# Four-layer graph network on one core: first-edge scatters split between two passes, deeper buffers, layer 1's maps and sums interleaved

### What is the reference?

```
xs_e = xs[src]; xv_e = xv[src]
out_s = (einsum('eu,uo->eo', xs_e * es[:, None], W_ss) / sqrt(64)
         + einsum('eud,ed,uo->eo', xv_e, ev, W_vv) / sqrt(3 * 32)) / sqrt(2)
out_v = ...                                    # the same kind, W_sv and W_vs
messages = concatenate([out_s, out_v]) * sigmoid(edge_scalars @ W_rad.T + b_rad)
agg = segment_sum(messages, dst, num_segments=n)
h = x + agg;  y = h @ (L_s, L_v)
...
x = layernorm(x + layer0(x));  x = layernorm(x + layer1(x))
x = layernorm(x + layer2(x));  x = layernorm(x + layer3(x))
```

### Which lines change?

- `prepare` scatters only the first 294 of the 392 columns of row numbers. They are issued straight from two tables that stay in SBUF (`first_nodes`, `row_ids`), in straight-line code, without the copies of batches. The other 98 are issued in edge layer 0, one after the four gathers of each step; every fourth step copies four columns of both tables first and waits until the earlier scatters have landed.
- x and h have four buffers in `prepare`, gathered rows four in the edge passes of layers 0, 1 and 2 (the loops are unrolled by four for that). Layer 2's gathered rows lose 64 unused columns of their buffer.
- In edge layer 1 the sums of the step before stand between the turns and the maps of a step, and ScalarE's copies are ordered likewise.

```diff
+LATE = 1
 def prepare(pr):
-        xa = [sb(f"p_xa{p}", [P, STEP]) for p in range(2)]
-        xb = [sb(f"p_xb{p}", [P, P]) for p in range(2)]
-        hs = [sb(f"p_h{p}", [P, SUB, D]) for p in range(2)]
+        xa = [sb(f"p_xa{p}", [P, STEP]) for p in range(4)]
+        xb = [sb(f"p_xb{p}", [P, P]) for p in range(4)]
+        hs = [sb(f"p_h{p}", [P, SUB, D]) for p in range(4)]
...
-            rolled(pool, T // batch, [(first_edges, 0)])
+            for k in range((SUB - LATE) * T):
+                pool.indirect_dma_start(
+                    out=pr.first, out_offset=bass.IndirectOffsetOnAxis(ap=pr.first_nodes[:, k:k + 1], axis=0),
+                    in_=pr.row_ids[:, k:k + 1], in_offset=None, bounds_check=T * STEP - 1, oob_is_err=False,
+                ).then_inc(sig[f"first_stored{k % 2}"], 16)
...
-                reach(sp, sig["h_product"], t - 1)
+                reach(sp, sig["h_product"], t - 3)
...
-                reach(dve, sig[f"h_stored{p}"], dma_count(t - 2, p, 16))
+                reach(dve, sig[f"h_stored{p}"], dma_count(t - 4, p, 16, 4))
 class EdgeCommon:
     def gather(self, pool, t, p4):
-        reach_gate(pool, sig[self.rows_read], t - 1, sig["pool_gate"])
+        reach_gate(pool, sig[self.rows_read], t - self.deep + 1, sig["pool_gate"])
+class LateFirstEdges:
+    def store(self, pool, t, p):
+        if p == 0:
+            reach_gate(pool, sig["first_stored"], 16 * LATE * t, sig["pool_gate"])
+            tiles = bass.ds(t * LATE + (SUB - LATE) * pr.T, 4 * LATE)
+            pool.tensor_copy(self.nodes[:, :], pr.first_nodes[:, tiles]).then_inc(sig["first_copied"], 2)
+            pool.tensor_copy(self.rows[:, :], pr.row_ids[:, tiles]).then_inc(sig["first_copied"], 2)
+            reach_gate(pool, sig["first_copied"], dma_count(t, p, 4, 4), sig["pool_gate"])
+        for k in range(LATE * p, LATE * (p + 1)):
+            pool.indirect_dma_start(
+                out=pr.first, out_offset=bass.IndirectOffsetOnAxis(ap=self.nodes[:, k:k + 1], axis=0),
+                in_=self.rows[:, k:k + 1], in_offset=None, bounds_check=pr.T * STEP - 1, oob_is_err=False,
+            ).then_inc(sig["first_stored"], 16)
 def edges_conv(...):
-        ec = EdgeCommon(pr, ctx, sig, [(pr.table_a, 0)], into, "messages", D + 2 * NV, banks=1)
+        ec = EdgeCommon(pr, ctx, sig, [(pr.table_a, 0)], into, "messages", D + 2 * NV * cross, banks=1, deep=4)
-            rolled(pool, T, [(lambda t, p: ec.gather(pool, t, p), 0)], 4)
+            rolled(pool, T, [(lambda t, p: ec.gather(pool, t, p), 0)] + firsts, 4)
 def edges_layer1(pr):
-            def map_step(t, p):
-                reach(pe, sig["products"], t + 1)
-                turn(t, p, 0)
+            def map_and_sum(t, p):
+                maps, summing = present(t, T), present(t - 1, T)
+                if maps:
+                    reach(pe, sig["products"], t + 1)
+                    turn(t, p, 0)
                 reach(pe, sig["scaled"], t)
+                reach(pe, sig["sel_made"], t)
                 for k in range(SUB):
-                    if k + 1 < SUB:
+                    if maps and k + 1 < SUB:
                         turn(t, p, k + 1)
-                    linear(t, p, k)
-            def sum_step(t, p):
-                reach(pe, sig["scaled"], t + 1)
-                reach(pe, sig["sel_made"], t + 1)
-                for k in range(SUB):
-                    sums(t, p, k)
-            rolled(pe, T, [(map_step, 1), (sum_step, 2), (radial, 0)])
+                    if summing:
+                        sums(t - 1, 1 - p, k)
+                    if maps:
+                        linear(t, p, k)
+            rolled(pe, T, [(map_and_sum, 1, 1), (radial, 0)])
```

More of the change, by code:

```diff
@@ L161, in prepare @@
     nc, T, pr.name = pr.nc, pr.T, "p"
-    batch = next(k for k in (7, 4, 2, 1) if T % (2 * k) == 0)
     with ExitStack() as ctx:
@@ L167, in prepare @@
         no_edge = sb("no_edge", [P, T * SUB], I32)
-        row_ids = sb("row_ids", [P, T * SUB], I32)
         tile_rows, before_last = sb("tile_rows", [T, SUB]), sb("before_last", [T, SUB])
@@ L172, in prepare @@
         later = sb("later", [T, 2, T])
-        first_idx = [sb(f"first_idx{p}", [P, batch * SUB], I32) for p in range(2)]
-        first_rows = [sb(f"first_rows{p}", [P, batch * SUB], I32) for p in range(2)]
         same = sb("same_as_previous", [P, T, SUB])
@@ L196, in _ @@
             pool.memset(no_edge[:, :], T * STEP).then_inc(sig["zeros_made"], 1)
+            pool.memset(pr.first_nodes[:, T * SUB:], 0).then_inc(sig["zeros_made"], 1)
+            pool.memset(pr.row_ids[:, T * SUB:], 0).then_inc(sig["zeros_made"], 1)
             pool.wait_ge(sig["same"], 3)
@@ L199, in _ @@
             pool.wait_ge(sig["none_stored"], 16)
[L201 to L214, removed]
-            rolled(pool, T // batch, [(first_edges, 0)])
+            for k in range((SUB - LATE) * T):
[3 more added lines that the diff above has]
+                ).then_inc(sig[f"first_stored{k % 2}"], 16)
             for p in range(2):
-                pool.wait_ge(sig[f"first_stored{p}"], 16 * batch * SUB * (T // batch // 2))
+                pool.wait_ge(sig[f"first_stored{p}"], 16 * len(range(p, (SUB - LATE) * T, 2)))
         @block.sync
@@ L226, in _ @@
             sp.dma_start(pr.attr[:, :], pr.d["node_attr"]).then_inc(sig["resident"], 16)
-            sp.dma_start(row_ids[:, :], pr.d["row_ids"]).then_inc(sig["rows_loaded"], 16)
+            sp.dma_start(pr.row_ids[:, 0:T * SUB], pr.d["row_ids"]).then_inc(sig["rows_loaded"], 16)
             sp.dma_start(tile_rows[:, :], pr.d["tile_rows"]).then_inc(sig["rows_loaded"], 16)
@@ L239, in _ @@
                     sp.dma_start(tile_masks[:, j, h, :], mask[:, j * P:(j + 1) * P + 1]).then_inc(sig["rows_stored"], 16)
-            sp.wait_ge(sig["zeros_made"], 2)
+            sp.wait_ge(sig["zeros_made"], 4)
             sp.dma_start(pr.first.rearrange("(p r) c -> p (r c)", p=P), no_edge[:, :]).then_inc(sig["none_stored"], 16)
@@ L245, in load @@
             def load(t, p):
-                reach(sp, sig["h_product"], t - 1)
+                reach(sp, sig["h_product"], t - 3)
                 sp.dma_start(xa[p][:, :], pr.d["xT_wide"][:, bass.ds(t * STEP, STEP)]).then_inc(sig[f"x_loaded{p}"], 16)
                 sp.dma_start(xb[p][:, :], pr.d["xT_narrow"][:, bass.ds(t * P, P)]).then_inc(sig[f"x_loaded{p}"], 16)
-            rolled(sp, T, [(load, 0)])
+            rolled(sp, T, [(load, 0)], 4)
             sp.wait_ge(sig["zero_rows"], 16 * len(pr.sums))
@@ L263, in product @@
             def product(t, p):
-                reach(pe, sig[f"x_loaded{p}"], dma_count(t, p, 32))
+                q = p % 2
+                reach(pe, sig[f"x_loaded{p}"], dma_count(t, p, 32, 4))
                 reach_gate(pe, sig["h_out"], t - 1, sig["pe_gate"])
                 for j in range(SUB):
-                    pe.matmul(acc_a[p][:, j, :], xa[p][:, j * P:(j + 1) * P], w[:, 0:P], start=True, stop=True)
-                pe.matmul(acc_b[p][:, 0:P], xb[p][:, :], w[:, P:2 * P], start=True, stop=True).then_inc(sig["h_product"], 1)
-            rolled(pe, T, [(product, 0)])
+                    pe.matmul(acc_a[q][:, j, :], xa[p][:, j * P:(j + 1) * P], w[:, 0:P], start=True, stop=True)
+                pe.matmul(acc_b[q][:, 0:P], xb[p][:, :], w[:, P:2 * P], start=True, stop=True).then_inc(sig["h_product"], 1)
+            rolled(pe, T, [(product, 0)], 4)
         @block.vector
@@ L305, in _ @@
             dve.wait_ge(sig["same"], 1)
-            dve.scalar_tensor_tensor(out=index[:, :, 1, :], in0=same[:, :, :], scalar=float(SCR), in1=index[:, :, 2, :],
+            dve.scalar_tensor_tensor(out=pr.first_nodes[:, 0:T * SUB].rearrange("p (t j) -> p t j", j=SUB), in0=same[:, :, :], scalar=float(SCR), in1=index[:, :, 2, :],
                                      op0=ALU.mult, op1=ALU.add).then_inc(sig["same"], 1)
@@ L314, in out @@
                 reach(dve, sig["h_product"], t + 1)
-                reach(dve, sig[f"h_stored{p}"], dma_count(t - 2, p, 16))
+                reach(dve, sig[f"h_stored{p}"], dma_count(t - 4, p, 16, 4))
                 a = pr.attr[:, bass.ds(t * SUB, SUB)].unsqueeze(2)
-                dve.tensor_tensor(hs[p][:, :, 0:P], acc_a[p][:, :, :], a.to_broadcast([P, SUB, P]), ALU.mult)
-                dve.tensor_tensor(hs[p][:, :, P:D], acc_b[p][:, 0:P].rearrange("p (j c) -> p j c", j=SUB),
+                dve.tensor_tensor(hs[p][:, :, 0:P], acc_a[p % 2][:, :, :], a.to_broadcast([P, SUB, P]), ALU.mult)
+                dve.tensor_tensor(hs[p][:, :, P:D], acc_b[p % 2][:, 0:P].rearrange("p (j c) -> p j c", j=SUB),
                                   a.to_broadcast([P, SUB, NV]), ALU.mult).then_inc(sig["h_out"], 1)
-            rolled(dve, T, [(out, 0)])
+            rolled(dve, T, [(out, 0)], 4)
         @block.scalar
@@ L328, in store, with __init__ @@
                     sig[f"h_stored{p}"], 16)
-            rolled(act, T, [(store, 0)])
-            for p in range(2):
```

(75 more changed lines are left out.)

### Where does the old version spend its time?

How to read it: one execution, slowest core, us unless ns; L and a number is a source line. 1 busy time by engine, 2 the same in 40 slices (tenths; PEclk the granted TensorE clock), 3 DMA queues, 4 the chain that set the end, 5 groups by cost and what they waited for, 6 DMA issues and landing times. The chain is left out here.

```text
span 6852.4 us, 142378 instructions
## 1 busy us (share of the span) xinstructions
PE 5176.7 (76%) x33666; PEld 4717.2 (69%) x33666; DVE 5024.0 (73%) x17401; ACT 3619.9 (53%) x9222; POOL 4012.2 (59%) x4009
## 2 busy tenths in 40 slices
PE   3445999744458887998999566648888888886777
PEld 3334888644447776998777465548888888886777
DVE  2114888689976764776777599968888888886787
ACT  0001555478854445998555389953444444443555
POOL 5765555477756665776666466644444445442776
PEclk6556999955579998999999889977888888887777
DMA  7775555488855554887555489953333333332676
GB/s 134 117 111 132 157 157 158 118 226 234 232 163 150 149 148 131 231 229 201 156 155 160 113 249 268 262 161 76 78 78 78 78 78 78 78 78 61 183 195 183
DMA packets 835187, 1031.91 MB, mean 151 GB/s; under 512 B 239251, under 2 KB 544036, under 8 KB 834990
## 3 DMA queue, kind: packets, MB, share of 16 engines
q1 hardware_dynamic: 637454, 700.88, 36.2%
q0 software_dynamic: 183552, 298.16, 19.7%
q10 hardware_dynamic: 14112, 32.12, 1.6%
HBM read 632.17 MB, written 398.48 MB: 150 GB/s over the span
## 5 line engine op out<-in xcount | busy, mean ns | idle before, releaser
L475 POOL DMA_INDIRECT n_s_rows<-sums,n_s_idx x1568 | 1588.6, 1013 | 670.4 <-issue 444.7
L380 POOL DMA_INDIRECT l_e_g<-table_a,l_e_gidx x1176 | 1165.9, 991 | 1233.3 <-DVE l_rows L1985 601.5
L1893 ACT ACTIVATE l_turned<-l_turn_ps 128x384 f32<-128x384 f32 x784 | 365.3, 489 | 820.8 <-PE l_turn_ps L1793 813.7
L410 ACT ACTIVATE l_e_out<-l_e_sums 128x192 f32<-128x192 f32 (+3 forms) x1568 | 478.5, 311 | 413.3 <-PE l_e_sums L848 148.1
L1793 PE MATMUL l_turn_ps<-ident,l_msg 128*128 128x128 f32 x2352 | 436.7, 317 | 208.8 <-DVE l_msg L2009 202.7
L665 PE MATMUL l_m_ps<-l_w,l_turned 128*128 128x96 f32 (+2 forms) x3920 | 543.6, 270 | 2.7 <-ACT l_turned L713 1.8
L665 PEld LDWEIGHTS l_m_ps<-l_w,l_turned 128*128 128x128 f32 x3920 | 526.3, 192 | 18.0 <-ACT l_turned L713 16.5
L713 ACT ACTIVATE l_turned<-l_turn_ps 128x384 f32<-128x384 f32 (+1 forms) x784 | 335.1, 437 | 371.6 <-PE l_turn_ps L658 366.1
L380 POOL DMA_INDIRECT l_e_g<-table_x,l_e_gidx x392 | 395.0, 1008 | 230.0 <-DMA l_e_gidx<-in_edge_index 123.3
L380 POOL DMA_INDIRECT l_e_g<-table_c,l_e_gidx x392 | 433.0, 1105 | 131.2 <-issue 131.2
L1793 PEld LDWEIGHTS l_turn_ps<-ident,l_msg 128*128 128x128 f32 x2352 | 339.5, 178 | 218.7 <-issue 202.6
(11 more groups left out here) (280 smaller groups left out, 16707.1 us busy)
## 6 DMA issues: line engine op xcount, KB each, us to landing
l_e_drow<-in_dst_rows SPq DMA_DIRECT2D x392, 257.0 KB, 3.8
table_x<-n_x SPq DMA_DIRECT2D x196, 320.0 KB, 4.2
n_x<-table_x SPq DMA_DIRECT2D x196, 320.0 KB, 3.6
table_a<-n_f SPq DMA_DIRECT2D x196, 320.0 KB
sums<-l_e_out SPq DMA_DIRECT2D x98, 384.0 KB
sums<-l_e_out SPq DMA_DIRECT2D x98, 328.0 KB
sums<-l_e_out SPq DMA_DIRECT2D x98, 324.0 KB
table_a<-p_h ACTq DMA_DIRECT2D x98, 320.0 KB
```

Of the source, the lines that this page charges most:

```text
L380: pool.indirect_dma_start(out=self.rows_in[k][p][:, j, 0:D], out_offset=None, in_=table, in_offset=bass.IndirectOffsetOnAxis(ap=self.gathe ...
L410: act.activation(self.out[p][:, j, 0:self.width], self.o_ps[k % 2][:, 0:self.width], ACT.Copy).then_inc(self.sig["out_ready"], 1)
L475: pool.indirect_dma_start(out=self.rows[p][:, j, :], out_offset=None, in_=self.sums, in_offset=bass.IndirectOffsetOnAxis(ap=self.idx[p][:, ...
L1893: act.activation(turned[k % 2][:, :], turn_ps[k % 2][:, 0:3 * P], ACT.Copy).then_inc(sig["turn_taken"], 1)
```

### How long did it take before?

| | |
|---|---|
| time, median of 3 runs | 6823.76 us (6815.6 to 6824.22) |
| profiled execution, its own time | 6854.22 us |
| its span in the trace | 6852.4 us |
| TensorE / VectorE / ScalarE / GpSimd busy | 76% / 73% / 53% / 59% |
| DMA, mean over the span | 151 GB/s |

### What did the forecast say?

It took `prepare` to be bound by two nearly equal flows, GpSimd's scatters and the DMA-waiting row loop, and edge layer 0 by TensorE. Gains 120 - 5 + 40 + 5 = 160 us gave 6664 us, 8 times in 10 between 6600 and 6745.

### Did it help?

New time over old: 0.9952, so close to no change.

The changed kernel takes 6796.78 us (median of 13 runs, 6771.85 to 6809.96), the kernel before 6826.50 us in the same comparison (13 runs, 6809.37 to 6839.12). The ratio is 0.9952, with a 95% interval of 0.9939 to 0.9964: about 30 us faster, where 160 were forecast. The profiled executions have spans of 6800.5 and 6852.4 us, 51.9 us apart.

The account below looks back on a forecast made before the run.

Parts of the forecast that it names:

- forecast 5 us slower: Edge layer 0: five GpSimd DMAs at 1.35 us, 6.75 us, just fit a 7.1 us step; 5 us lost.
- forecast 120 us less: `prepare`: fewer scatters and four buffers shorten both GpSimd's work and the row loop by about 130 us; 120 counted.
- where 0.86 was assumed: `prepare`: the row loop becomes DMA-limited; the work left, at a 0.86 busy share, takes 415 us.
- GpSimd's flow: `prepare`: GpSimd needs 528 us for 392 scatters, about 396 us for 294, 132 less.
- The rival that the forecast named: Edge layer 0: indirect DMAs at 1.9 us make steps 9.5 us, 235 us more; about 6935 us; slower overall given 0.04.
- forecast 40 us, half of TensorE's idle time: Edge layer 1: sums fill part of TensorE's 79 us idle but no longer cover VectorE's scaling; half counted, 40 us.
- forecast 5 us from deeper buffers: Edge layer 2: the change gives a gain of about 5 us.

### Why was the prediction wrong?

The main cause: the forecast summed the passes that the change edits and put the others at nothing, without a reason; and edge layer 3, whose source the change does not edit, got 106 us slower (1764.9 to 1871.0) at a granted clock of 0.74 in place of 0.81, with the same number of matmuls and no longer waits. One part of the change is enough for it, the unrolling of loops in the earlier passes from two to four steps: the kernel before with that alone, all buffers and the order of work as they were, spent 1858.3 us in that pass and 6913.43 in all. Moving the later tiles in SBUF alone (1765.1 us) or interleaving layer 1 alone (1765.3) did not move it; giving it back its old semaphore numbers, as far as they were free (1877.9), or taking the late scatters away (1868.6) did not bring it back. How longer loops elsewhere reach into that pass stays open.

The second step that failed is edge layer 0, forecast 5 us slower and measured 97. Without edge layer 3's 106 us the profiled kernel would be 158 us faster than the one before, close to the 160 of the forecast, but by luck, as errors of both signs cancel:

- **`prepare`, forecast 120 us less: right in mechanism, too small.** It took 443.3 us in place of 601.8. Kernels whose `prepare` was the old one took 584 to 602 us, so the gain is 141 to 158. With four buffers the DMA engines ran at a share of 0.99 where 0.86 was assumed. Putting the 98 scatters back into it, with four buffers kept, cost it 132 us (575.1), just what the forecast had worked out for GpSimd's flow; it counted 120.
- **Edge layer 0, forecast 5 us lost because five indirect DMAs of GpSimd fit into a step: a step that failed.** It lost 97 us, and not on GpSimd. With the late DMAs issued but writing nothing the pass took 762.9 us, with them writing 860.1, with none 758.8. The forecast priced the scatter by the time of the engine that issues it; the price is paid on the DMA engines when its single integers are written: the pass's other packets, the same 79,849, took 545 us of all 16 engines with the writes and 385 without. Loads of features and indices came late, TensorE waited up to 3.8 us for the features (27 times in 600 us), and after the stall shown its clock was down at half. The Trainium skill (DMA: Bandwidth & Descriptors, "Why small descriptors are slow (HBM only)") says that each packet costs a fixed overhead whatever its size; no run here shows whether that is what the integers cost, as the trace lists no packets of theirs. In what way the writes hold up the others stays open. The split of the scatters was thus worth 30 us (132 in `prepare`, 101 in edge layer 0), and not the 115 (120 less 5) that were counted for it and the four buffers together.
- **The rival that the forecast named, GpSimd becoming the limit of edge layer 0 at 235 us: the right place, the wrong resource**, and less than half of its price (97 us). GpSimd was busy 539.7 of 860 us there.
- **Edge layer 1, forecast 40 us, half of TensorE's idle time: too small by 19.** It took 615.7 us in place of 674.4; the interleaving alone gave 622.0 and made the whole 0.9924 (0.9898 to 0.9949) of the kernel before. The sums filled the wait for ScalarE, and the wait for VectorE's scaling that came instead is 0.74 us in a step (62.1 us in 84).
- **Edge layer 2, forecast 5 us from deeper buffers: a gain of 24.5 from another cause.** The longer loops with two buffers gave 635.2 us, the whole change 632.1.

### What carries over to other kernels?

A transfer of single integers is to be priced by what its writes take from the DMA engines (here 161 us of all 16 for 98 scatters), not only by the time of the engine that issues it; room on that engine does not make a pass able to take it. A loop in which TensorE waits once in each step can lock into a pattern with the clock, and such a pass has to be measured again after any edit of the program, also one in another pass. When a sum of passes is forecast, the passes that are not edited need a term and a width too, here 100 us in 1765.

### What did the runs show of the hardware?

- The time of edge layer 3 fell into separate groups in ten profiled programs: 1764.9 to 1765.3 us in three and 1858.3 to 1880.1 in six, with the same source of the pass and the same 8870 matmuls in all nine, and 1912.2 with a tiny copy added to each step; the granted clock (windows of 1500 or 1600 us in the pass) went with it, 0.81 to 0.82, 0.74 to 0.75 and 0.73.
- The same program, the changed kernel with a tiny copy added to each step of edge layer 3, took 6538.17 us once, at a mean granted clock of 0.864, and 6838.39 to 6848.4 us three times, at 0.812 to 0.814; no trace shows why.
- With the integers of 98 scatters written, the 79,849 packets that the trace lists in a pass (110.92 MB) took 545 us of all 16 DMA engines; with the same scatters writing nothing, the same packets took 385 us.
- Gathers that read one and the same row for about a quarter of the nodes made the node pass of layer 0 slower, 662.3 us in place of 599.9, with the same number of gathers.
- Indirect DMAs whose rows all lie beyond the bound cost GpSimd its time (540.0 us busy in the pass, 539.7 with the writes) and the pass 4 us (762.9 in place of 758.8 without them): TensorE was busy 149.74 of 150 us beside them.
